# Up products ahead of the next tile's transposes in ten steps of a routed expert layer

## The diff under test

In the steps j = 9 to 13 of each round TensorE issues the up products of block j+1 ahead of the wait and the transposes of block j+2. In all other steps the order stays gate, turn, up, down. No instruction is added or removed, and no other engine's program is changed.

```diff
@@ b_tensor, the loop over steps
+        inverting = COUNT_AT < j <= INVERT_AT + 4
         if after is not None:
             gate(after)
+            if inverting:
+                up(after)
         if third is not None:
             if j == COUNT_AT + 1:
                 pe.wait_ge(r.ranked.sem, r.ranked.at(rnd))
             if INVERT_AT < j <= INVERT_AT + 4:
                 pe.wait_ge(r.inverted.sem, r.inverted.at(4 * rnd + j - INVERT_AT - 1))
             turn(third)
-        if after is not None:
+        if after is not None and not inverting:
             up(after)
         if now is not None and now.out is not None:
             down(now)
```

## The computation

```python
for j in range(C):
    residual = xf
    gate = (xf @ router_W[j] + router_b[j]) / TEMP
    biased = gate + gate_bias[j]
    _, ids = jax.lax.top_k(biased, TOPK)
    ...
    h = jnp.einsum('nh,ehi->eni', xf, exp_Wup) + exp_bup[:, None, :]
    h = jax.nn.silu(jnp.einsum('eni,eij->enj', h, exp_Wg) + exp_bg[:, None, :]) * h
    eo = jnp.einsum('eni,eih->enh', h, exp_Wdown) + exp_bdown[:, None, :]
    combined = jnp.einsum('ne,enh->nh', weights, eo)
    s = (xf @ share_Wup + share_bup).reshape(-1, NS, I)
    s = jax.nn.silu(s @ share_Wg + share_bg) * s
    share_out = (s @ share_Wdown + share_bdown).sum(axis=1)
    y = residual + combined + share_out
    ...
```

## Baseline

| | before |
|---|---|
| median time, 3 runs | 2152.43 us (2152.11 to 2153.11) |
| the profiled execution: its own time, its span | 2145.8 us, 2144.0 us |
| TensorE matmul busy | 1784.8 us (83%) |
| VectorE busy | 1421.4 us (66%) |
| ScalarE busy | 1044.0 us (49%) |
| GpSimd busy | 926.0 us (43%) |
| mean granted clock of TensorE | 0.913 of full speed |
| chain that ended last, by engine | PE 45%, POOL 17%, issue 16%, DVE 13%, ACT 5%, DMA 3% |
| of the chain, gathers (POOL L1601) and scatters (POOL L1608) | 6% and 6% |

### Its profile

One profiled execution on the slowest core, in us unless ns is written; L12 is line 12 of the kernel. 1 busy time (PEld: TensorE's weight loads), 2 busy tenths in 40 slices (PEclk: granted clock), 3 DMA queues, 4 the chain that ended last, 5 costly groups with the idle time before them and its releaser, 6 DMA issues.

```text
span 2144.0 us, 31646 instructions
## 1 busy us (share of the span) xinstructions
PE 1784.8 (83%) x11154; PEld 1569.4 (73%) x11154; DVE 1421.4 (66%) x2509; ACT 1044.0 (49%) x2062; POOL 926.0 (43%) x952
## 2 busy tenths in 40 slices
PE   3799999999978979999759799996478973799990
PEld 1788888888867868888647688886256773799990
DVE  3465565555524887776555877775799688588877
ACT  4244334433422434555345345553688552688872
POOL 0223232223212114777611147776456233788845
PEclk7999999999997989999968899999699966799995
DMA  5000000000023221666534216664600013578847
GB/s 206 1 1 11 10 10 0 10 10 10 0 84 108 98 67 48 194 197 187 166 123 138 68 47 190 199 186 139 221 30 1 1 50 118 178 273 271 273 162 240
DMA packets 145939, 231.61 MB, mean 108 GB/s; under 512 B 28050, under 2 KB 103060, under 8 KB 140820
## 3 DMA queue, kind: packets, MB, share of 16 engines
q1 hardware_dynamic: 122196, 165.47, 23.5%
q0 software_dynamic: 23616, 64.52, 10.2%
HBM read 174.07 MB, written 55.33 MB: 107 GB/s over the span
## 4 chain that ended last, share of the span: by engine, by line
PE 45%; POOL 17%; issue 16%; DVE 13%; ACT 5%; DMA 3%; SPq 0%; POOLq 0%; DVEq 0%; ACTq 0%
PE bank L147 26%; POOL got L1601 6%; POOL b_kept L1608 6%; PE bank L1900 3%; PE bank L398 2%; DMA b_kept<-sent,b_scatter_i 2%; PE bank L410 1%; PE bank L1108 1%; POOL a_aTm L815 1%; PE bank L2123 1%; PE bank L1117 1%; DVE d_back L2464 1%; DVE x L2468 1%; PE bank L2115 1%; PE bank L2315 1%
## 5 line engine op out<-in xcount | busy, mean ns | idle before, releaser
L158 POOL TENSOR_TENSOR spare_g<-neg_half 128x1 f32<-128x1 f32 x96 | 26.5, 276 | 615.2 <-ACT a_sg L507 137.3
L147 PE MATMUL bank<-gT_hi,w_hi 128*128 128x512 f32 x592 | 249.3, 421 | 1.8 <-DVE gT_lo L1408 1.8
L147 PE MATMUL bank<-gT_hi,w_lo 128*128 128x512 f32 x592 | 240.5, 406 | 0.0
L147 PE MATMUL bank<-gT_lo,w_hi 128*128 128x512 f32 x592 | 239.7, 405 | 0.0
L1601 POOL DMA_INDIRECT got<-b_rows,b_gather_i x168 | 170.0, 1012 | 70.8 <-issue 49.7
L1608 POOL DMA_INDIRECT b_kept<-sent,b_scatter_i x168 | 172.0, 1024 | 62.0 <-issue 47.5
L1408 DVE TENSOR_TENSOR gT_lo<-bank,gT_hi 128x512 fp32r<-128x512 f32 x148 | 96.4, 685 | 118.6 <-ACT gT_hi L1225 76.4
L1250 ACT ACTIVATE m_hi<-gs 128x512 fp32r<-128x512 f32 x116 | 72.9, 633 | 179.1 <-DVE gs L1415 111.1
L147 PE MATMUL bank<-w_hi,m_hi 128*128 128x256 f32 x464 | 131.2, 283 | 11.9 <-DVE sent L1437 11.9
L147 PEld LDWEIGHTS bank<-gT_hi,w_lo 128*128 128x128 f32 x592 | 115.2, 195 | 28.1
L147 PEld LDWEIGHTS bank<-gT_hi,w_hi 128*128 128x128 f32 x592 | 115.9, 196 | 23.2 <-DVE gT_lo L1408 1.9
(11 more groups left out here) (448 smaller groups left out, 5775.1 us busy)
## 6 DMA issues: line engine op xcount, KB each, us to landing
v_raw<-in_units SPq DMA_DIRECT2D x39, 1024.0 KB
w_raw<-in_units SPq DMA_DIRECT2D x92, 256.0 KB
w_raw<-b_folded SPq DMA_DIRECT2D x44, 256.0 KB
b_rows<-x SPq DMA_DIRECT2D x16, 512.0 KB, 2.9
got<-b_rows SPq DMA_DIRECT2D x16, 512.0 KB, 4.0
got<-b_kept SPq DMA_DIRECT2D x16, 512.0 KB, 5.5
close_back<-b_kept SPq DMA_DIRECT2D x16, 512.0 KB, 8.5
d_back<-d_kept SPq DMA_DIRECT2D x16, 512.0 KB, 5.2
```

Of the source, the lines that this page charges most:

```text
L147: ins = pe.matmul(out, a, b, start=first and n == 0, stop=last and n == of - 1)
```

## A guess before measuring

It took a ring through VectorE's fixed order (gT_lo ahead of gs) to set the pace in steps 10 to 12, then GpSimd's gathers and scatters. Sum: 9.2 + 8 = 17 us, 2152.4 + 17 = 2169.5 us, range 2162 to 2179.

## Timing with the edit

New time over old: 1.0093, so slower.

| | before | after |
|---|---|---|
| median of the runs beside each other | 2154.27 us (10 runs, 2150.80 to 2159.59) | 2174.34 us (10 runs, 2166.51 to 2182.92) |
| ratio to before | | 1.0093, 95% interval 1.0074 to 1.0113 |
| profiled execution: its own time, its span | 2145.8, 2144.0 us | 2177.23, 2175.4 us |

The kernel became slower by 20.1 us (medians), 16 to 24 us by the interval (2154.27 x 0.0074 and x 0.0113). The two profiled executions lie 31 us apart, more than the medians: that of before was quicker than all ten runs of before, and that of after slower than the median of after.

A forecast was written before the change was run, and what follows sets the result against it.

The forecast's parts named there:

- The filled wait of 1.20 us for the ranks: Step j = 9, each round: up products fill TensorE's 1.20 us wait, worth nothing, as TensorE then stands 6.76 us for ScalarE's table.
- Each of three steps gets 2.1 us longer: Steps j = 10 to 12: turn delayed 2.81 us, 0.59 and about 0.1 regained; inverse 2.1 us later, 6.4 us a round.
- The pause before the inverse: TensorE before the inverse, steps j = 10 to 12: its gap of 0.86 us grows to about 3.0.
- the first gather comes later by another 2.8 us: Step j = 13: the turn, which releases GpSimd's first gather, is again 2.8 us later; first round loses 9.2 us in all.
- In the second round 8 us: Chain stays on TensorE three more steps: 6.4 us lost, up to 9.2 if the first sorted turn waits; summed as 8.
- the low clock: Gaps of about 3 us may lower TensorE's clock for inverse and gate: one to two us more in each of six steps.

## Afterwards

### Why the prediction was right

The measured 2174.34 us lies 4.8 us above the predicted 2169.5, within the range of 2162 to 2179. Slower was given 0.93.

The main cause: in three steps of each round the transposes of the next tile (the turn) went behind the 12 up products. ScalarE rounds their result (gT_hi) and VectorE takes the rest (gT_lo), and both had run beside the up products. Now they came after them, and gs, the VectorE operation that multiplies the up products in, stands behind gT_lo in VectorE's program. Through gs, its rounded copy on ScalarE (m_hi) and ScalarE's copy of the one-hot table it delays the inverse, the product on TensorE that ends the step, whose distance from the last grew from 12.01 to 13.98 us. With the change in those three steps alone the kernel took 15.1 us more. With gs and the two operations behind it on VectorE (joined, m_lo) also moved ahead of gT_lo, and nothing else, the loss was gone: 2148.12 us beside 2152.26 of before (ratio 0.9986, interval up to 1.0001).

Point by point:

- *The filled wait of 1.20 us for the ranks is worth nothing.* Right. With the change in that step alone the kernel took 2152.52 us beside 2152.62. The wait came back before the first inverse as 8.16 in place of 6.76 us, and that inverse came 20.30 us after the counts (the product on TensorE that starts the chain to it), where it had come after 20.31, since it hangs on VectorE's and ScalarE's chain.
- *Each of three steps gets 2.1 us longer.* Right: 1.97 us. That is the turn's delay of 2.8 less the wait of 0.6 that the second gs had, less the 0.1 between the two, and less 0.15 that the forecast left out: ScalarE's gT_hi had begun 0.78 us after the turn (802.08 - 801.30), right behind ScalarE's work on the gate products, and with the change it began 0.63 us after it (805.43 - 804.80). The pause before the inverse was put at about 3.0 us and came out at 2.87.
- *In the last of the five steps the first gather comes later by another 2.8 us, and the loss is carried on by GpSimd.* Right: 8.70 us later from the counts in the first round, where 9.2 was forecast. With the change in that step alone the kernel took 5.6 us more, the gather came 2.8 us later after the last inverse in both rounds, and the first turn that needs gathered rows waited 2.04 us for them.
- *In the second round 8 us, as its chain stays on TensorE for some steps more.* Right where the clock stays up. With ten further products put into each pause before the inverse, the clock was 1.00, the first gather came 8.8 us later from the counts (73.23 against 64.44 before), and the fourth turn behind the last inverse, where the chain of before passes from TensorE to GpSimd, 8.1 us later (100.06 against 91.97). In the profiled execution of the change alone the gather came 14.5 us later. The further 5.7 us go with the low clock, which the forecast had left out of its sum and put only into its upper end, at one to two microseconds for each of six steps. The clock fell in none of the three steps of the first round; in the second round its fall cost 2.7 us (16.70 against 13.98 from the second inverse to the third), 1.3 (15.32) and 1.5 from the last inverse to the gather (10.19 against 8.66).
- *Why the median is 4.8 us above the forecast is not shown.* The traced delays without the clock are 16.8 to 17.5 us (8.70 in the first round, 8.1 to 8.8 in the second), those with it 23.2, and the measured 16 to 24 us hold both. For the clock speaks that of the twelve executions on record of the changed kernel the six of up to 2172.1 us had mean granted clocks of 0.908 to 0.911, and the six of 2176.6 us and more 0.901 to 0.908. Against it speaks that with the pauses filled (0.910 to 0.913) the median was 2175.24 us, no lower. The other candidate lies between the first gather and the second counts, where the profiles of the three kernels with longer steps took some 2 us more than most others.

On the order: the Trainium skill, "Perfetto Trace Analysis", section "Tensor Engine Instruction (MATMUL, LD_WEIGHTS)", states that ScalarE, VectorE and GpSimd are strictly first in, first out, while TensorE can pull weight loads ahead. For VectorE the trace agrees: it idled 3.58 us ahead of gT_lo and did gs, whose products ended before 805.0, only at 807.27. On the clock: after the pause of 2.86 us before the second inverse of the second round the products of 512 columns started 0.43 us apart, against 0.23 us before it; those are the two levels, 1.2 and 2.4 GHz. The Trainium skill, "TensorE: Matmul & The Clock Gate", section "What's actually happening", states that the throttled state is the default and that activity releases it. The trace agrees: with the products running without a gap behind that inverse, they were 0.23 us apart again from 1261.34 us on.

### What to carry to other kernels

Before moving an operation behind another on one engine, list who waits for it and what stands behind that waiter on the waiter's own engine: here nothing on TensorE waited soon for the operation moved (the turn), but its result stood on VectorE in front of the operation that set the step. In this kernel the turn is a short feeder whose result needs work on two other engines; it belongs ahead of the long products, so that this work runs beside them (12.01 us a step, against 13.98 behind them). If it goes behind, the order on the consumer has to be turned as well (11.68 us). And a wait of 1.2 us that is followed on the same engine by one of 6.8 us which hangs on another engine's chain was worth nothing.

### What the runs showed of the hardware

The same pause need not give the same clock. In one execution of the changed kernel TensorE paused 2.86 to 2.87 us before an inverse three times in the first round and stayed at 1.00, and after nearly the same pauses in the second round (2.86, 2.82 and 2.82 us) it fell: products of 512 columns started 0.43 us apart, and windows of 16 us over the second and third step had a mean granted clock of 0.79 and 0.89. With the change in the three steps that end with the second to fourth inverse alone it was the same (no fall in the first round, 0.89 in the second). Pauses of 0.52 us, with products put in, left it at 1.00 in both rounds, and so did the pauses of 0.86 us of the kernel before. The runs of the changed kernel spread over 16.4 us (2166.51 to 2182.92) and those of before beside them over 8.8 us. The slower half of the changed kernel's executions had the lower mean granted clocks (0.901 to 0.908, against 0.908 to 0.911); that the clock makes the spread fits, and isn't shown.
